# Experts' second layer accumulated in PSUM over hidden tiles weighted ahead of it

**Profiler page.** One profiled execution on the slowest core, in us unless ns is written; L12 is line 12 of the kernel. 1 busy time (PEld: TensorE's weight loads), 2 busy tenths in 40 slices (PEclk: granted clock), 3 DMA queues, 4 the chain that ended last, 5 costly groups with the idle time before them and its releaser, 6 DMA issues. The chain is left out here.

```text
span 1642.2 us, 41566 instructions
## 1 busy us (share of the span) xinstructions
PE 1493.4 (91%) x16128; PEld 1094.8 (67%) x16128; DVE 936.9 (57%) x2410; ACT 800.9 (49%) x1431; POOL 532.8 (32%) x739
## 2 busy tenths in 40 slices
PE   6789899999999998989899878886999799998998
PEld 2466676777777775666677656665677567666776
DVE  4688872323232325788636679887446466565442
ACT  2366663233323334666645456665544265554543
POOL 3345532111121211554332423343325144332331
PEclk9799999999999999999999878998999699999999
DMA  4765630000020200565200334344116667776021
GB/s 129 153 139 137 146 86 24 15 15 15 8 73 1 73 8 25 146 130 124 57 24 23 87 92 109 100 108 106 29 37 82 107 93 105 122 120 103 16 64 45
DMA packets 209316, 126.23 MB, mean 77 GB/s; under 512 B 143921, under 2 KB 192656, under 8 KB 203938
## 3 DMA queue, kind: packets, MB, share of 16 engines
q1 hardware_dynamic: 189162, 121.00, 34.1%
q10 hardware_dynamic: 19960, 2.57, 1.2%
HBM read 89.56 MB, written 33.18 MB: 75 GB/s over the span
## 5 line engine op out<-in xcount | busy, mean ns | idle before, releaser
L1100 ACT ACTIVATE prob<-banks 128x1024 f32<-128x1024 f32 x256 | 262.0, 1024 | 227.3 <-PE banks L620 226.4
L1381 DVE TENSOR_REDUCE negm<-banks 128x8 bf16<-128x1024 f32 x256 | 311.3, 1216 | 92.0 <-PE banks L598 89.1
L1222 ACT ACTIVATE hid<-banks 128x512 f32<-128x512 f32 x280 | 166.6, 596 | 354.5 <-PE banks L862 353.4
L879 PEld LDWEIGHTS banks<-wfc,hid 128*128 128x128 f32 (+1 forms) x2240 | 289.0, 193 | 12.5 <-issue 9.7
L879 PE MATMUL banks<-wfc,hid 128*128 128x144 f32 (+1 forms) x2240 | 295.7, 290 | 0.2 <-DVE gx L1411 0.2
L861 PE MATMUL banks<-hT,wfc 128*128 128x512 f32 x560 | 291.7, 602 | 0.5 <-ACT hid L1222 0.5
L1723 POOL TENSOR_TENSOR X<-X,gx 128x288 f32<-128x288 f32 x128 | 100.6, 799 | 463.8 <-DVE gx L1411 461.6
L862 PE MATMUL banks<-hr,rfc 66*128 66x512 f32 x280 | 225.9, 807 | 0.0
L598 PE MATMUL banks<-qk 54*128 54x128 bf16 (+1 forms) x2048 | 125.0, 244 | 70.7 <-DVE negm L1381 40.2
L616 PE MATMUL banks<-qk 54*128 54x128 bf16 (+1 forms) x2048 | 171.7, 238 | 6.6 <-ACT prob L1100 5.6
L631 PE MATMUL banks<-prob,V 128*32 128x128 f32 x4096 | 172.9, 289 | 2.4 <-ACT OT L1106 2.4
(11 more groups left out here) (148 smaller groups left out, 2263.0 us busy)
## 6 DMA issues: line engine op xcount, KB each, us to landing
qk<-qk_scr SPq DMA_DIRECT2D x336, 72.0 KB
gbuf<-gate_scr SPq DMA_DIRECT2D x64, 288.0 KB, 3.9
qk_scr<-parts SPq DMA_DIRECT2D x48, 288.0 KB, 2.7
qk<-qk_scr SPq DMA_DIRECT2D x48, 216.0 KB
qk<-tok_scr SPq DMA_DIRECT2D x112, 72.0 KB
qk_scr<-parts SPq DMA_DIRECT2D x48, 144.0 KB, 2.4
qk<-qk_scr SPq DMA_DIRECT2D x48, 144.0 KB
tok_scr<-parts SPq DMA_DIRECT2D x48, 96.0 KB, 4.7
```

Source lines behind the costliest of these rows:

```text
L879: mm = pe.matmul(bank[4 + q][:, C * (b % 2):C * (b % 2) + C], hid[0:rows, t, T * b:T * b + T], wfc2[0:rows, k, t, :], start=(t == 0), stop ...
L1100: act.activation(prob[:, 2 * (U % 2):2 * (U % 2) + 2, :], pairs[1][:], ACT.Exp, scale=scale).then_inc(a_exp, 1)
L1222: act.activation(hid[0:rows, t, :], bank[2 + i % 2][0:rows, :], func).then_inc(a_gelu, 1)
L1381: dve.tensor_reduce(negm[:, u // 2, :, 4 * (u % 2):4 * (u % 2) + 4], pairs[0][:].rearrange("q s (h k) -> q s h k", k=T), AX.X, ALU.max, ne ...
```

**Starting point.**

- time, median of 3 runs: 1641.44 us (1640.59 to 1644.76)
- the profiled execution's own time: 1644.07 us
- its span: 1642.2 us, granted TensorE clock 0.951
- busy, TensorE (matmul): 1493.4 us, 91%
- busy, VectorE: 936.9 us, 57%
- busy, ScalarE: 800.9 us, 49%
- busy, GpSimd: 532.8 us, 32%

**Computes.**

```python
xn = _modulate(_ln(x), sh_mlp, sc_mlp)
xf = xn.reshape(-1, C)                                    # 4096 x 144
topk_logits, topk_idx = jax.lax.top_k(xf @ w_gate, TOP_K) # 4 experts, 2 chosen
gates = jax.nn.softmax(topk_logits, axis=-1)
cw = jnp.sum(jax.nn.one_hot(topk_idx, NUM_EXPERTS, dtype=xf.dtype) * gates[..., None], axis=1)
hmid = jax.nn.gelu(jnp.einsum('tc,ech->eth', xf, w1) + b1[:, None, :], approximate=True)
eo = jnp.einsum('eth,ehc->etc', hmid, w2) + b2[:, None, :]
moe = jnp.einsum('te,etc->tc', cw, eo).reshape(B, N, C)
return x + g_mlp[:, None, :] * moe
```

**Change tried.** The gates are laid out by row: they are turned on TensorE (16 x 128), written to DRAM and read back as a broadcast to all 128 partitions (1 MB in SBUF for each group, `gates_by_row`). VectorE multiplies each GELU tile with them (`weighted`), so all experts' products can accumulate in the same two banks, which a matmul of zero operands clears (`expert_second`). Two experts' last 64 channels share one tile, whose weights lie side by side: 18 hidden tiles to a group in place of 20. The second layer of tile j-3 follows the first of tile j. The weighted sum of the biases b2 is made on VectorE (`biases`) and added once. The gates of group g+1 are found within group g, in four parts; those of group 0 during the last attention group.

```diff
+TILES = [(e, t) for e in range(E) for t in range(KT - 1 + e % 2)]
+NT = len(TILES)
+BEHIND = 3
...
+            def spread_weights(g):                       # SyncE
+                sp.wait_ge(d_ct, CR + g + 1)
...
+                sp.dma_start(cw_scr[g % 2].rearrange("e b t -> (e b) t"), turned_cw(g)).then_inc(q_cww, 16)
...
+                sp.wait_ge(q_cww, 16 * (g + 1))
+                sp.dma_start(gates_by_row(g).rearrange("p e t -> p (e t)"),
+                             cw_scr[g % 2].rearrange("e b t -> (e b t)").unsqueeze(0).to_broadcast([128, E * TG])) \
+                    .then_inc(q_gw, 16)
...
+            def turn_weights(g, o):                      # TensorE
+                pe.wait_ge(d_cw, CR + 16 * (g + 1))
+                pe.transpose(bank[o][0:E * G, T:2 * T], cw_t[:].rearrange("t e b -> t (e b)"), ident[:]).then_inc(s_ct, 1)
...
+                def expert_first(g, j, h):
+                    i, (e, t) = NT * g + j, TILES[j]
+                    at = HID * e + 128 * t + TAIL * (e % 2) if t < KT - 1 else HID * e - TAIL
+                    w, x = (a[:, at:at + 128] for a in (wfc1_t, rfc1_t))
+                    pe.wait_ge(a_gelu, CR + i - 1)
+                    pe.matmul(bank[2 + i % 2][:], w, hT[:, h, :], start=True, stop=False)
+                    pe.matmul(bank[2 + i % 2][:], x, hr[:, h, :], start=False, stop=True).then_inc(s_fc1, 1)
+
+                def expert_second(g, j):
+                    i, (e, t) = NT * g + j, TILES[j]
+                    for q in range(2 if j == 0 else 0):
+                        if g:
+                            pe.wait_ge(d_y, CR + 2 * (g - 1) + q + 1)
...
+                        pe.matmul(bank[4 + q][:, 0:2 * C], pick[:, 0, :], pick[:, 1:4, 0:2 * C // 3], start=True, stop=False)
+                    pe.wait_ge(d_hg, CR + i + 1)
+                    for b in range(G):
+                        mm = pe.matmul(bank[4 + b // 2][:, C * (b % 2):C * (b % 2) + C], hid[:, i % KT, T * b:T * b + T],
+                                       wfc2[:, e - (t == KT - 1), t, :], start=False,
+                                       stop=(j == NT - 1 and b % 2 == 1))
...
+                def expert_step(g, h):                   # TensorE
+                    for j in range(NT):
+                        expert_first(g, j, h)
+                        if j < KT:
+                            after_tile(g, j)
+                        if j >= BEHIND:
+                            expert_second(g, j - BEHIND)
...
+                        if g < 7 and j == 8:
+                            gate_logits(g + 1, 0)
+                        if g < 7 and j == 14:
+                            turn_weights(g + 1, 0)
...
+                    for j in range(NT - BEHIND, NT):
+                        expert_second(g, j)
...
+                def weighted(g, j):                      # VectorE
+                    i, (e, t) = NT * g + j, TILES[j]
+                    dve.wait_ge(a_gelu, CR + i + 1)
+                    if j == 0:
+                        dve.wait_ge(q_gw, 16 * (g + 1))
+                    w = gates_by_row(g)
+                    if t == KT - 1:
+                        x = hid[0:TAIL, i % KT, :]
+                        dve.tensor_tensor(x, x, w[0:TAIL, e - 1, :], ALU.mult)
+                        x = hid[TAIL:128, i % KT, :]
+                        ins = dve.tensor_tensor(x, x, w[TAIL:128, e, :], ALU.mult)
+                    else:
+                        x = hid[:, i % KT, :]
+                        ins = dve.tensor_tensor(x, x, w[:, e, :], ALU.mult)
+                    ins.then_inc(d_hg, 1)
...
+                def add_biases(g, q):
+                    dve.wait_ge(s_y, CR + 2 * g + q + 1)
+                    dve.wait_ge(d_bi, CR + E * (g + 1))
+                    at = acc[:, 2 * q:2 * q + 2, :]
+                    dve.tensor_tensor(at, pair_of(4 + q), at, ALU.add).then_inc(d_y, 1)
...
-                    for b in (2 * q, 2 * q + 1):
-                        y = bank[4 + q][:, C * (b % 2):C * (b % 2) + C]
                         w = cw[:, b, e:e + 1]
                         if e == 0:
-                            ins = dve.tensor_scalar(acc[:, b, :], y, w, None, ALU.mult)
+                            ins = dve.tensor_scalar(acc[:, b, :], b2rows[:, e, :], w, None, ALU.mult)
                         else:
-                            ins = dve.scalar_tensor_tensor(acc[:, b, :], y, w, acc[:, b, :], ALU.mult, ALU.add)
+                            ins = dve.scalar_tensor_tensor(acc[:, b, :], b2rows[:, e, :], w, acc[:, b, :],
+                                                           ALU.mult, ALU.add)
...
+                        if g < 7 and j in (9, 10, 11, 13):
+                            top2(g + 1, min(j - 9, 3), 0)
+                        if g < 7 and j == 14:
+                            copy_weights(g + 1, 0)
```

More of the change, by code:

```diff
@@ L452, in attention @@
                         far_weights(g)
+                    if l == 0 and g == 7:
+                        spread_weights(0)
                     if l == 0 and 1 <= g <= 4:
@@ L472, in mlp @@
                         sp.dma_start(wproj[:, g, :], io.proj_w[g][0:CM, :]).then_inc(q_wq[g - 1], 16)
+                    if l == 0 and g < 7:
+                        spread_weights(g + 1)
                     if l < 3 and l != 1 and g in (4, 6):
@@ L664, in project, with gate_logits @@
                 mm.then_inc(s_pj, 1)
+            def gate_logits(g, o):
+                k = 8 + g
+                h = slot_of(k)
+                if g:
+                    pe.wait_ge(d_top, CR + 2 * g)
+                    pe.wait_ge(d_ct, CR + g)
+                else:
+                    pe.wait_ge(q_wg, 16)
+                    pe.wait_ge(d_ws, CR + 3)
+                wait_normed(k)
+                for b in range(G):
+                    out, at = bank[o][:, E * b:E * b + E], slice(T * b, T * b + T)
+                    pe.matmul(out, hT[:, h, at], wgate[:], start=True, stop=False)
+                    mm = pe.matmul(out, hr[0:REM - 2, h, at], rgate[:], start=False, stop=True)
+                mm.then_inc(s_lg, 1)
+            def turn_weights(g, o):
+                pe.wait_ge(d_cw, CR + 16 * (g + 1))
+                pe.transpose(bank[o][0:E * G, T:2 * T], cw_t[:].rearrange("t e b -> t (e b)"), ident[:]).then_inc(s_ct, 1)
             def start_layer(l):
@@ L736, in attention @@
                             to_tokens(nb)
+                        if l == 0 and (g, u) == (6, 6):
+                            pe.wait_ge(a_ht, CR + 4 * (NTH[m0 + 9] + 1))
+                            gate_logits(0, 6)
+                        if l == 0 and (g, u) == (7, 5):
+                            turn_weights(0, 6)
                         if u == 0:
@@ L855, in mlp @@
                 pe.wait_ge(a_exp, CR + 8 * N)
[L857 to L868, removed]
+                def first(f0, h, t):
+                    i, at = f0 + t, HID * (l - 1) + 128 * t
+                    pe.wait_ge(a_gelu, CR + i - 1)
+                    pe.matmul(bank[2 + i % 2][:], wfc1_t[:, at:at + 128], hT[:, h, :], start=True, stop=False)
+                    pe.matmul(bank[2 + i % 2][:], rfc1_t[:, at:at + 128], hr[:, h, :], start=False, stop=True) \
+                        .then_inc(s_fc1, 1)
@@ L873, in second @@
+                def second(g, f0, b):
+                    k, q, i1 = l - 1, b // 2, m0 + g
+                    if b % 2 == 0:
+                        if g == 0:
+                            pe.wait_ge(a_ot, CR + UNITS * N)
+                            pe.wait_ge(d_gate, CR + 2 * m0 - 2)
                         else:
@@ L882, in second @@
                         mm.then_inc(s_y, 1)
[L884 to L892, removed]
                 def turn(k, i6, i7):
@@ L976, in after_seq @@
                         pe.wait_ge(q_wq[l], 32)
[L977 to L980, removed]
+                    if l == 2 and g == 7:
+                        if b == 0:
                             pe.wait_ge(q_mask, 16 * 12)
@@ L1001, in mlp @@
                     if l == 0:
[L1002 to L1015, removed]
+                        expert_step(g, h)
+                        continue
+                    f0 = fc1_base[l] + KT * g
+                    for t in range(KT):
+                        first(f0, h, t)
+                        after_tile(g, t)
+                    for b in range(G):
+                        second(g, f0, b)
+                        after_seq(g, b)
+                    if g == 0:
+                        project(l, N - 1, 0, 6)
+                        project(l, N - 1, 1, 7)
                 if l == 1:
@@ L1211, in after_tiles, with expert_step @@
                             part1(N + (g - 4) // 2, m, 6 if m == 1 else 7)
-                for g in range(8):
[L1214 to L1226, removed]
+                def expert_step(g):
+                    turned, nxt = turned_mlp(l, g), (g - 4) // 2
+                    for j in range(NT):
```

(159 more changed lines are left out.)

116 lines of the change are left out of this document (72 added, 44 removed).

**Forecast.** The prediction took TensorE to bound the expert stage: 33 us of matmuls out, less 3.6 us put back and 4 us for ends and waits, about 26 us off, so 1615 us, between 1605 and 1632.

**After the run.** Run time went down by 1.6%.

The changed kernel takes 1621.16 us (median of five runs, 1606.2 to 1625.05) where the kernel before takes 1641.44 us (1635.02 to 1651.05). The ratio is 0.9842, with a 95% interval of 0.9806 to 0.9878: 26 us faster, between 20 and 32. The two medians alone stand 20.3 us apart, at the lower end of that interval. The profiled execution took 1606.2 us, with the highest granted clock (0.959) of the five; the others had 0.943 to 0.947. So the two traces, 1642.2 and 1604.4 us of span, show a larger difference than the medians do.

What follows compares the result with a forecast made beforehand.

Steps and rivals of the forecast that it cites:

- the sum: Expert stage: 33 us of matmuls out in eight groups, minus 3.6 put back, minus 4 for ends: about 26 us.
- what comes out of TensorE comes off the end: Expert stage: TensorE is the bound, so matmuls taken out shorten the kernel; 4.15 us a group, 33 us in eight.
- three tiles of lead cover the multiply: Tile to second layer: about 6 us of TensorE work covers 1.5 us of GELU and multiply unless VectorE is held up.
- The tightest spot: Gates to next group: copy, write and read need some 11 to 15 us within about 16 us of TensorE work.
- The strongest way to a slower kernel: Every group: late gates or held-up VectorE multiplies cost 4 to 5 us, kernel about 1650 us; chance of slower 0.07.
- the 4 us for the stage's ends: Expert stage: 4 us lost to its beginning and end and small waits where three second layers run bare.

Runs made afterwards that it cites:

- first comparison: The changed kernel against the kernel before: 1621.16 us (median of five runs) against 1641.44 us, ratio 0.9842.
- the second: The changed kernel, unaltered, timed once more against the kernel before: 1617.56 us (six runs), ratio 0.9828.

**Why the prediction was right, and where its terms were off.**

The prediction was about 26 us off the end, 1615 us. Measured were 26 us (20 to 32) in the first comparison and 28 us (22 to 34) in the second, as ratios of 0.9842 (0.9806 to 0.9878) and 0.9828 (0.9791 to 0.9865). The medians stood 20 us apart in the first and 32 us in the second, where the averages (six runs against 16) stood 30 us apart. So the true gain lies nearer 30 us than 20, and that it reads as 26 us is in part luck.

**The main cause is the tile that two experts' last 64 channels share.** TensorE bounds the expert stage (in the changed kernel it was busy for 298.04 us of the 298.73 us of seven groups), and sharing takes two first-layer tiles and eight second-layer matmuls out of each group of four sequences, 18 tiles in place of 20. With the whole change kept but each expert's tail in a 128-row tile of its own again, the kernel took 1651.65 us against 1649.08 us for the kernel before, ratio 1.0001 (0.9972 to 1.003). From there to the 1617.56 us of the changed kernel are 34 us (on two chips, on which the kernel before took 1649.1 and 1649.5 us); the sum had 33 us for what is taken out. So the weighting ahead of the second layer, the accumulation of all experts in one place and the search for the gates one group ahead bring no gain by themselves. They may cost a little: the executions with the tails apart had a clock of 0.951 on average and those of the kernel before beside them 0.948, and among the latter 0.010 of clock goes with some 13 us, so at equal clock they would be about 4 us slower (an estimate; the clearing and the turn measured 0.37 us in each of eight groups, 3 us). They are what makes the sharing possible, since rows of two experts can be summed by one matmul only once each has its gate.

**The step "what comes out of TensorE comes off the end" held.** A group of the expert stage fell from 46.72 to 42.68 us, 4.04 us less. The sum had 4.15 us of matmuls taken out and 0.45 us put back, 3.7 us. Clearing two banks measured 0.26 us and turning the gates 0.11 us, 0.37 us together, close to the estimate. Issuing the shared tile's second layer twice lengthened a group by 1.93 us, 0.241 us a matmul, where the sum had 0.246 us. In the kernel before, a matmul on 65 rows cost what one on 128 rows did: 285 against 286 ns for an instruction on average. The search for the gates moved into the middle of the group at the same cost, as the prediction had it: its matmuls take 320.91 - 318.96 = 1.95 us there and took 585.37 - 583.42 = 1.95 us before. Of the weight load, the Trainium skill says in TensorE: Matmul & The Clock Gate, Step-by-step: what each phase is for, that its timing scales with the column count while the row count does not matter. On the rows the trace of the kernel before agrees: 189 ns on average for 1024 loads of 128 rows, 191 ns for 256 loads of 65 rows.

**The step "three tiles of lead cover the multiply" held.** The second layer of a tile follows three first layers later, and its matmuls never waited for a weighted tile (0.0 us idle before them in the stage), though VectorE's multiplies took 697 ns each, about the 0.68 us that was reckoned. That held even at a group's start, where no second layer runs in between and the lead is 347.36 - 342.73 = 4.6 us in place of the reckoned 6 us. With the multiplies cut to 8 of 512 tokens, some 85 us less work for VectorE (128 multiplies of 697 ns and 32 halves of 683 ns became 144 of 179 ns), the kernel took 1620.77 us against 1617.56 us for the changed kernel on the same chip: nothing was to be had there.

**The tightest spot was less tight than reckoned.** The prediction gave the gates 11 to 15 us from their turn to their landing, out of about 16 us up to the next group's first use. Both figures were off. In the trace the first use, VectorE's first multiply, came 344.65 - 333.45 = 11.2 us after the turn, and TensorE's first second-layer matmul 347.36 - 333.45 = 13.9 us after it, so that gates as slow as reckoned would have been late for the multiply. But they needed only 7 us: the read of 1 MB, issued 2.2 us after the turn, landed in 4.7 us (median of eight, 4.2 to 6.6 us), where I had estimated 6 to 10 from 288 KB in 3.9 us. More than three times the bytes took 0.8 us more. In the group with the slowest read 1.5 us were left. The strongest way to a slower kernel, late gates or VectorE held up by "several times the work", did not come about: VectorE had 229 us of work in the stage in place of 123 us, under twice as much, and it waited for gates once, 5.9 us in the first group, and TensorE 1.5 us behind that, for a normalised output of the attention stage that VectorE computes after its first multiply.

**The term that was off is the 4 us for the stage's ends.** It was put there for the beginning and end of the stage and for small waits where three second layers run bare at a group's end, and hardly any of it shows (a wait of 1.5 us in the first group). The bare matmuls ran at 0.245 us each without a wait. The gate matmuls of the first group, which had stood alone ahead of the first tile for 258.43 - 256.38 = 2.05 us, now run within the attention stage, and that stage hardly grew: the first tile of the experts started at 255.38 us in one trace of the changed kernel and at 258.05 us in another, against 256.38 us for the gate matmuls before. The whole expert stage went from 380.3 to 345.5 us in the one and to 347.0 us in the other, 34.8 and 33.3 us less, where the sum had 26 us. Without the 4 us, and with the 0.37 us a group that was measured for what is put back, the sum is 33.2 - 3.0 = 30 us, the distance of the averages.

**What is left open** are the 5 to 9 us between the 33 to 35 us of the stage and the 26 to 28 us of the ratios. Part of it can be the clock: the stage had 1.00 in the traces of the changed kernel and 0.99 in the one before, and a hundredth of 380 us is 3.8 us (an estimate, since the clock is given to two digits). Behind the stage the traces had 1003.5 and 1003.3 us against 1005.5 us before, the first of them at a clock of 0.95 against 0.94, so at equal clock that stretch was not shorter there. The clock over a whole execution is not lower in the changed kernel: 0.949 on average over six runs, 0.950 over 16 runs of the kernel before. The intervals of the two ratios reach to 32 and 34 us, so that the rest may be no more than the spread of single executions.

**To carry to other kernels.**

When TensorE bounds a stage, count tiles whose contraction rows or output channels are only partly used: here they cost like full ones, and two of them can share one if what kept their sums apart, here the gate of each expert, is applied ahead of the matmul by an engine that idles. Look for that idle engine and for the lead it needs (here 697 ns of multiply against three tiles, 4.6 to 6.2 us) before anything else, and prove the cause with a kernel that keeps all the rearranging and undoes the sharing alone. Undo it in the same form as before, since a half-filled tile can bring a cost that the second layer of neither kernel had (here 0.38 us for each tile on 64 rows).

**What the runs showed of the hardware.**

Matmuls on 64 rows between matmuls on 128 rows cost TensorE 0.38 us each time it went there and back: 0.08 us ahead of the eight 64-row instructions, 0.20 us behind them and 0.10 us in the following first layer. With 32 such tiles the kernel took 1668.27 us, against 1651.65 us with the same tiles filled up to 128 rows with zeros (ratios to the kernel before 1.0111 and 1.0001). The kernel before, whose tails had 65 rows (64 channels and the bias), showed none of it: an expert's 20 second-layer matmuls, four of them on 65 rows, ran at 0.246 us each.

The Trainium skill bears on it in TensorEngine Tiling (Array Packing), Tiling Modes, Key Properties: "Mode switching requires drain", and it lists 64-row tiles as a mode apart from 128 rows. The trace is in line with it, with gaps of 0.08 us and 0.20 us at the two switches; that a drain fills them, no run shows.
